# Two constant streams per unit on TensorE in a cross attention of a two-layer decoder

## The chip, the cores and the metric

The kernel runs on all eight cores of one Trainium2 chip. Each core computes 8 of the 64 sequences and talks to no other core. The metric is the device time of the slowest core in microseconds (us), lower is better. A core has five engines with queues of their own, kept in step by semaphores: TensorE (PE, its weight loads PEld), VectorE (DVE), ScalarE (ACT), GpSimd (POOL) and SyncE (SP), which only issues DMAs here. TensorE's clock has two levels in the rows of this case, 1.2 GHz (written 0.50) and 2.4 GHz (written 1.00).

## The reference

A decoder of two layers on x (64 sequences of 128 positions, width 128), float32, with a layer norm after each residual:

```python
x = _layernorm(x + causal_attention_with_alibi(x))         # 16 heads of 8
x = _layernorm(x + masked_cross_attention(x, ctx_1024))
x = _layernorm(x + experts_top2_of_8(x))
x = _layernorm(x + state_space_block_and_memory(x))
x = _layernorm(x + cross_attention(x, ctx_1024))           # the stage of the change
x = _layernorm(x + experts_grouped_top2_of_8(x))

# cross_attention, 16 heads of 8, 128 queries, 77 keys:
logits = einsum('bhqd,bhkd->bhqk', query, key_) / sqrt(8)
attn = softmax(logits, axis=-1)
out = einsum('bhqk,bhkd->bhqd', attn, value)
return concat(out) @ Wo + bo
```

## The kernel before, in words

The six stages follow one another, each in a block of its own with a hand-written queue per engine. One function, `attention_phase`, makes both the causal attention at the start (`causal=True`, tiles named `ca_...`) and the cross attention behind the state-space stage (`causal=False`, tiles named `xa_...`). It treats 8 sequences in two groups of four. A unit is four of the 16 heads of one sequence, so a sequence has 4 units, a group 16, and the stage 32 (`LAST`). Each engine runs the same count of steps; a step does pieces of several units that lie at different points of the pipeline.

What happens to unit n:

- PE, `score_pair` (L350, L355): queries by keys for two units at once, into one of four PSUM tiles `scores`. In the causal stage each of the two units first gets the mask, a matmul of `ident16` with `causal16` repeated four times, 128x512 in bf16 (L350).
- DVE, `maxima` (L518): the negative maximum over the keys.
- ACT, `exps` (L452): four exponentials into `probs` (two buffers), which also give the row sums. It signals `exped`.
- PE, `turn` (L364): four transposes of `probs` against a float32 identity into the one PSUM tile `pT`. It signals `turned`.
- DVE, `copy_turned` (L525): `pT` into `probsT` (eight buffers). It signals `copied`.
- PE, `weigh_values` (L375): one quarter of probabilities by values of the sequence before, into `sums`.

Once a sequence: the inverse sums are transposed (L383), ACT copies them (L460), DVE multiplies (L541), PE projects out (L391, L392), DVE adds x and takes statistics (L547, L549). During the first group the projections of the second group's queries, keys and values are set between the units (L322 to L332, by the list `tiles`); ACT evicts queries (L436), DVE keys (L498), and POOL splits them into parts for f16 (L622, L625). During the stage ACT and POOL also split the weights of the experts (L2123, L2130).

PE's queue for one step t is, in this order: `turn(t-1)`; at even t `score_pair(t+2)`; `weigh_values`, with L383 in the last quarter; a projection, if one is listed; at every fourth step `project_out`. `turn(n)` waits for `exped` of unit n and for `copied` of unit n-1, since `pT` has one buffer. The exponentials of unit n wait for `turned` of unit n-2.

Of the kernel before, what the change touches and what calls it, by code (L numbers as in the profile page):

```python
# [29 lines left out]
B, T, D = BATCH // CORES, 128, 128  # L30
# [78 lines left out]
def after(eng, sem, count):  # L109


    if not isinstance(count, int) or count > 0:
        eng.wait_ge(sem, count)
# [27 lines left out]
def aggregate(nc, dve, at, stats, mv, halves, stat, parts, aggr, count=G):  # L141


    diff, square, m2 = (halves[:, i, :] for i in range(3))
    dve.wait_ge(stat, count * at + count)
    nc.vector.tensor_tensor(diff, stats[:, :, 1], stats[:, :, 4], ALU.subtract).then_inc(parts, 1)
    nc.vector.tensor_tensor(m2, stats[:, :, 2], stats[:, :, 5], ALU.add).then_inc(parts, 1)
    dve.wait_ge(parts, 4 * at + 2)
    nc.vector.scalar_tensor_tensor(mv[:, :, 0], diff, 0.5, stats[:, :, 4], ALU.mult, ALU.add).then_inc(parts, 1)
    nc.vector.scalar_tensor_tensor(square, diff, 0.25, diff, ALU.mult, ALU.mult).then_inc(parts, 1)  # L150
    dve.wait_ge(parts, 4 * at + 4)
    nc.vector.scalar_tensor_tensor(mv[:, :, 1], m2, 1.0 / D, square, ALU.mult, ALU.add).then_inc(aggr, 1)


def attention_phase(nc, phases, x, weights, const, streams, causal, first_loads, last_loads, needs, split, narrow=None, x_loaded=None):
# [10 lines left out]
    HG = H // 4  # L166
# [5 lines left out]
    with ExitStack() as stack:  # L172
# [30 lines left out]
        pT = s.ps("pT", [128, 512])  # L203
# [27 lines left out]
        copied = s.sem("copied")  # L231
# [59 lines left out]
        with nc.Block() as block:  # L291
# [15 lines left out]
            def _(pe):  # L307
# [50 lines left out]

                def turn(n):

                    pe.wait_ge(exped, n + 1)
                    after(pe, copied, n)
                    for hg in range(HG):
                        last = nc.tensor.transpose(pT[0:kn, T * hg:T * hg + T], probs[:, n % 2, hg, :], const["ident"][:])  # L364
                    last.then_inc(turned, 1)
# [28 lines left out]
                def step(t):  # L394

                    g, u = t // UNITS, t % UNITS
                    if 0 <= t - 1 < LAST:
                        turn(t - 1)
                    if t % 2 == 0 and t + 2 < LAST:
                        score_pair(t + 2)  # L400
                    if 0 <= t - 5 < LAST:
                        weigh_values((t - 5) // 4, (t - 5) % 4)
                        if (t - 5) % 4 == 3:
                            turn_inverses((t - 5) // 4)
                    if g + 1 < NG and u in at_step:
                        project(g + 1, (g + 1) % 2, at_step[u])
                    if t % 4 == 3 and 11 <= t < LAST + 11:
                        project_out(t // 4 - 2)
# [74 lines left out]
            def _(dve):  # L483
# [74 lines left out]
                def step(t):  # L558

                    g, u = t // UNITS, t % UNITS  # L560
                    if t + 1 < LAST:
                        maxima(t + 1)
                    if 0 <= t - 1 < LAST:
                        copy_turned(t - 1)
                    if g + 1 < NG and u - 1 in at_step:
                        evict_k(g + 1, (g + 1) % 2, at_step[u - 1])
                    if t % 4 == 1 and 5 <= t < LAST + 5:
                        invert(t // 4 - 1)
                    if t % 4 == 2 and 10 <= t < LAST + 10:
                        normalise(t // 4 - 2, t // 4 % 2)  # L570
                    if t % 4 == 0 and 12 <= t < LAST + 12:
                        if x_loaded is not None and t == 12:
                            dve.wait_ge(x_loaded, 16)
                        add_x(t // 4 - 3, (t // 4 - 3) % G)
                    if u == 9 and g >= 1:
                        aggregate(nc, dve, g - 1, stats, mv, halves, stat, parts, aggr)
                    if g >= 1 and g < NG and 11 <= u < 11 + G:
                        norm(g - 1, (u - 11,))
                    if g == NG and u == 11:
                        norm(g - 1, range(G))  # L580
# [83 lines left out]
def masked_xattn_phase(nc, phases, x, weights, const, streams):  # L664
# [6 lines left out]
    with ExitStack() as stack:  # L671
# [42 lines left out]
        with nc.Block() as block:  # L714
# [77 lines left out]
            def _(dve):  # L792
                weights.wait(dve)

                def statistics(norm, i, src):

                    for b in range(G):
                        dve.wait_ge(summed[norm], i + 1 if norm == 1 else G * i + b + 1)
                        nc.vector.bn_stats(stats[:, i, b, :], src[:, i, b, :]).then_inc(stat[norm], 1)
                    aggregate(nc, dve, i, stats[:, i], mv[:, i], halves[:, i], stat[norm], parts[norm], aggr[norm])  # L800
# [90 lines left out]
def moe_phase(nc, phases, x, weights, split_weights, const, grouped, out=None, stored=None):  # L891
# [16 lines left out]
    with ExitStack() as stack:  # L908
# [48 lines left out]
        with nc.Block() as block:  # L957
# [176 lines left out]
            def _(dve):  # L1134
# [128 lines left out]
                def statistics(g, slot):  # L1263

                    dve.wait_ge(added, E * g + E)
                    for b in range(G):
                        nc.vector.bn_stats(stats[:, b, :], acc[:, slot, b, :]).then_inc(stat, 1)
                    aggregate(nc, dve, g, stats, mv, halves, stat, parts, aggr)
# [1047 lines left out]
```

## Time and profile before

| what | us |
|---|---|
| median of 3 runs | 773.02 |
| the runs | 773.02, 789.12, 770.0 |
| the profiled execution | 771.65 |
| its span on the slowest core (core 5) | 769.8 |
| spans of the eight cores | 763.2 to 769.8 |

The span runs from the first to the last instruction of a core; some 2 us lie around it. Times in the rows below are counted from the start of the span. A busy PE need not be at its peak, since the ends of matmuls are modelled. "Idle before" in brackets at the end of a row is the time the engine waited, and for whom.

### The profile page before, as it was taken

To read this page: it belongs to the slowest core of one execution; us is meant where nothing else is said; L and a number is where in the kernel's file an instruction comes from. 1 tells how busy PE (TensorE), PEld (TensorE's weight loads), DVE (VectorE), ACT (ScalarE), POOL (GpSimd) and SP (SyncE) were. 2 spreads that over 40 slices of the span, in tenths; PEclk is the share of its full clock that TensorE was granted. 3 is DMA by queue.
4 is the path that set the end of the run, shared out by engine and by line. 5 is a ranking of instruction groups with operands and counts; after the bars stand their busy time and mean duration, and the time that the engine had idled before them with its cause. 6 is when DMAs were issued, how large, how long until landed. Compare 5 with 4: busy or idle time off the path is not lost. (4 is left out here: it accounts for less than half of the span.)

```text
span 769.8 us, 11304 instructions; the slowest of 8 cores (763.2 to 769.8 us)
## 1 busy us (share of the span) xinstructions
PE 559.5 (73%) x3464; PEld 359.6 (47%) x3464; DVE 563.1 (73%) x1034; ACT 415.9 (54%) x1217; POOL 392.9 (51%) x338
## 2 busy tenths in 40 slices
PE   3688865329897466677777868584766689969895
PEld 1344535215465234455555546463543446535563
DVE  2667854665787127999999999999957555747986
ACT  1468923117454448677676767653413677617452
POOL 3446222213343318878897877959516461403452
PEclk9789955659999658999999999987886695559998
DMA  7750001000000053542706254242000000000000
GB/s 174 199 171 2 1 2 33 0 1 1 1 1 1 28 134 113 194 115 107 220 4 218 40 181 103 118 104 117 0 1 17 2 1 1 1 1 1 1 16 15
DMA packets 20183, 46.98 MB, mean 61 GB/s; under 512 B 6318, under 2 KB 9471, under 8 KB 19354
## 3 DMA queue, kind: packets, MB, share of 16 engines
q1 hardware_dynamic: 20122, 46.25, 20.2%
q8 instruction: 28, 0.46, 0.2%
q14 instruction: 33, 0.27, 0.1%
HBM read 45.46 MB, written 0.79 MB: 60 GB/s over the span
## 5 line engine op out<-in xcount | busy, mean ns | idle before, releaser
L2005 POOL TENSOR_TENSOR ss_push<-ss_b_all,ss_drive 128x1024 f32<-128x1024 f32 x64 | 150.5, 2354 | 25.8 <-DVE ss_drive L1481 25.1
L1879 DVE TENSOR_TENSOR_SCAN ss_state_ps<-ss_decay_ps,ss_push 128x512 f32<-128x512 f32 x128 | 150.7, 1218 | 17.4 <-ACT ss_decay_ps L1757 8.8
L1757 ACT ACTIVATE ss_decay_ps<-ss_delta,ss_neg_a 128x254 f32<-128x254 f32 x256 | 107.9, 463 | 47.1 <-DVE ss_state_ps L1879 43.9
L1890 DVE TENSOR_TENSOR ss_part<-ss_state_ps,ss_c_all 128x1024 f32<-128x1024 f32 x64 | 78.3, 1224 | 2.2
L1572 PE MATMUL ss_y_ps<-ss_folded_part,w_first_ident 128*128 128x256 f32 x128 | 45.8, 441 | 45.9 <-POOL ss_folded_part L2017 45.7
L1576 PE MATMUL ss_y_ps<-ss_part,w_first_ident 128*128 128x256 f32 x256 | 74.1, 417 | 0.0
L2017 POOL TENSOR_TENSOR ss_folded_part<-ss_part 128x256 f32<-128x256 f32 x64 | 46.8, 731 | 45.6 <-DVE ss_part L1890 45.6
L1576 PEld LDWEIGHTS ss_y_ps<-ss_part,w_first_ident 128*128 128x128 f32 x256 | 54.5, 213 | 9.1
L1342 POOL TENSOR_TENSOR em_hid_low<-em_hid,em_hid_high 128x512 f16<-128x512 f32 x24 | 27.7, 1159 | 52.4 <-ACT em_hid_high L1105 51.9
L1572 PEld LDWEIGHTS ss_y_ps<-ss_folded_part,w_first_ident 128*128 128x128 f32 x128 | 21.5, 201 | 61.9 <-POOL ss_folded_part L2017 58.7
L452 ACT ACTIVATE ca_probs<-ca_scores,ca_neg_max 128x128 f32<-128x128 f32 x128 | 45.7, 400 | 8.3 <-DVE ca_neg_max L518 8.0
L1342 POOL TENSOR_TENSOR gm_hid_low<-gm_hid,gm_hid_high 128x512 f16<-128x512 f32 x24 | 27.9, 1164 | 42.9 <-ACT gm_hid_high L1105 42.4
L452 ACT ACTIVATE xa_probs<-xa_scores,xa_neg_max 128x77 f32<-128x77 f32 x128 | 40.1, 349 | 7.0 <-DVE xa_neg_max L518 6.3
L525 DVE COPY xa_probsT<-xa_pT 77x512 f32<-77x512 f32 x32 | 21.9, 686 | 29.3 <-PE xa_pT L364 29.3
L1231 DVE SCALAR_TENSOR_TENSOR em_hid<-em_up_ps,w_moe_d_up_b,em_act_gate 128x512 f32<-128x512 f32 x32 | 23.8, 747 | 20.7 <-ACT em_act_gate L1097 12.1
L364 PE MATMUL xa_pT<-w_first_ident,xa_probs 128*77 128x128 f32 x128 | 30.8, 387 | 7.6 <-ACT xa_probs L452 5.1
L525 DVE COPY ca_probsT<-ca_pT 128x512 f32<-128x512 f32 x32 | 22.0, 688 | 17.8 <-PE ca_pT L364 17.7
L1097 ACT ACTIVATE em_act_gate<-em_gate_ps,w_moe_d_gate_b 128x512 f32<-128x512 f32 x32 | 22.0, 689 | 23.4 <-PE em_gate_ps L975 21.4
L622 POOL TENSOR_TENSOR ca_high<-ca_full,w_first_head_rows 128x512 f16<-128x512 f32 x12 | 13.3, 1109 | 35.1 <-ACT ca_full L436 18.5
L364 PEld LDWEIGHTS xa_pT<-w_first_ident,xa_probs 128*77 128x77 f32 x128 | 23.3, 220 | 16.7 <-ACT xa_probs L452 12.3
L364 PE MATMUL ca_pT<-w_first_ident,ca_probs 128*128 128x128 f32 x128 | 23.2, 311 | 10.6 <-ACT ca_probs L452 6.3
L452 ACT ACTIVATION_READ_ACCUMULATOR ca_probs<-ca_scores,ca_neg_max 128x1 f32 x128 | 30.6, 239 | 0.0
(413 smaller groups left out, 1573.7 us busy)
## 6 DMA issues: line engine op xcount, KB each, us to landing
ss_b_all<-bc_dram SPq DMA_DIRECT2D x32, 512.0 KB, 9.9
ss_c_all<-bc_dram SPq DMA_DIRECT2D x32, 512.0 KB, 10.1
w_moe_d_gate<-d_gate SPq DMA_DIRECT2D x1, 1024.0 KB
w_moe_d_up<-d_up SPq DMA_DIRECT2D x1, 1024.0 KB
w_moe_d_down<-d_down SPq DMA_DIRECT2D x1, 1024.0 KB
w_moe_e_gate<-e_gate SPq DMA_DIRECT2D x1, 1024.0 KB, 7.3
w_moe_e_up<-e_up SPq DMA_DIRECT2D x1, 1024.0 KB, 10.3
w_moe_e_down<-e_down SPq DMA_DIRECT2D x1, 1024.0 KB, 11.8
```

The source lines that it names most:

```text
L364: last = nc.tensor.transpose(pT[0:kn, T * hg:T * hg + T], probs[:, n % 2, hg, :], const["ident"][:])
L452: last = nc.scalar.activation(probs[:, u % 2, hg, :], scores[:, n % SCORES, kn * hg:kn * hg + kn], ACT.Exp, bias=neg_max[:, n % SCORES, hg ...
L525: nc.vector.tensor_copy(probsT[:, n % TURNED, :], pT[0:kn, :]).then_inc(copied, 1)
L1231: ins = nc.vector.scalar_tensor_tensor(hid[:, k % 4, :], up_ps[:, k % 2, :], w["up_b"][:, k:k + 1], act_gate[:, k % 2, :], ALU.add, ALU.mult)
L1342: nc.gpsimd.tensor_tensor(hid_low[:, k % SLOTS, :], hid[:, k % 4, :], hid_high[:, k % SLOTS, :], ALU.subtract).then_inc(hid_low_pool, 1)
L1572: last = nc.tensor.matmul(y_ps[:, h, 0:N], const["ident"][:], folded_part[:, (folds(g, u) - 1) % 2, :], start=False, stop=False)
L1576: last = nc.tensor.matmul(y_ps[:, h, 0:N], const["ident"][:], part[:, u % PARTS, i, :], start=False, stop=u == UNITS - 1 and i == CH - 1)
L1757: last = nc.scalar.activation(seq(decay_at(n)[:, i, :]), seq(delta[:, slot, h, :]), ACT.Exp, scale=neg_a[:, h, CH * c + i:CH * c + i + 1])
L1879: nc.vector.tensor_tensor_scan(flat(state_ps[:, n % SLOTS]), flat(decay_at(n)), flat(push_all[:, n % PUSHES]), 0.0, ALU.mult, ALU.add).the ...
L1890: nc.vector.tensor_tensor(part[:, first:first + 2], state_ps[:], rows, ALU.mult).then_inc(weighted, 1)
L2005: nc.gpsimd.tensor_tensor(push_all[:, first:first + 2], rows, drive[:, slot].unsqueeze(2).to_broadcast([128, 2, CH, N]), ALU.mult).then_in ...
L2017: nc.gpsimd.tensor_tensor(folded_part[:, k % 2, :], part[:, u % PARTS, 0, :], part[:, u % PARTS, 1, :], ALU.add).then_inc(part_folded, 1)
```

## The change

In the cross attention (not in the causal one) each `turn` first runs two matmuls of 512 columns on constant bf16 tiles: `ident16` as weights, `causal16` repeated four times as the moving operand. They write `pT`, and the transposes that follow overwrite it. So that they may write it, the wait for the copy of the unit before stands first; the wait for the exponentials follows the two matmuls. The result is unchanged. In the causal stage only the two waits change places.

```diff
--- before.py
+++ after.py
@@ -150,6 +150,12 @@
     nc.vector.scalar_tensor_tensor(square, diff, 0.25, diff, ALU.mult, ALU.mult).then_inc(parts, 1)
     dve.wait_ge(parts, 4 * at + 4)
     nc.vector.scalar_tensor_tensor(mv[:, :, 1], m2, 1.0 / D, square, ALU.mult, ALU.add).then_inc(aggr, 1)
+
+
+def keep_warm(nc, const, out, count):
+
+    for _ in range(count):
+        nc.tensor.matmul(out, const["ident16"][:], const["causal16"][:].unsqueeze(1).to_broadcast([128, 4, T]), start=True, stop=True)
 
 
 def attention_phase(nc, phases, x, weights, const, streams, causal, first_loads, last_loads, needs, split, narrow=None, x_loaded=None):
@@ -358,8 +364,10 @@
 
                 def turn(n):
 
+                    after(pe, copied, n)
+                    if not causal:
+                        keep_warm(nc, const, pT[:].rearrange("p (h t) -> p h t", h=HG), 2)
                     pe.wait_ge(exped, n + 1)
-                    after(pe, copied, n)
                     for hg in range(HG):
                         last = nc.tensor.transpose(pT[0:kn, T * hg:T * hg + T], probs[:, n % 2, hg, :], const["ident"][:])
                     last.then_inc(turned, 1)
```

## Rows read from the trace of the kernel before

**Rows 1.** The page: its first line, and the strips of 40 slices, in tenths.

```profile
span 769.8 us, 11304 instructions; the slowest of 8 cores (763.2 to 769.8 us)
...
PE   3688865329897466677777868584766689969895
...
PEclk9789955659999658999999999987886695559998
```

**Rows 2.** Stretches (from:to) of ca and xa: length, busy time by engine, granted clock.

```profile
core 5: us, PE busy (x) PEld busy (x) DVE busy (x) ACT busy (x) POOL busy (x), PEclk, DMA share, GB/s
28.50:41.10 12.60, 11.19 (x50) 5.92 (x50) 6.00 (x10) 8.60 (x43) 2.19 (x2) 0.50 0.48 109
51.30:72.10 20.80, 18.19 (x168) 10.20 (x167) 15.48 (x27) 15.23 (x71) 14.57 (x15) 1.00 0.01 5
72.10:99.10 27.00, 21.90 (x262) 12.93 (x260) 24.35 (x54) 23.89 (x125) 10.74 (x11) 1.00 0.01 2
600.50:611.10 10.60, 9.24 (x42) 5.59 (x41) 5.49 (x11) 8.59 (x48) 2.95 (x4) 0.50 0.00 1
611.10:624.70 13.60, 10.06 (x106) 5.46 (x104) 9.04 (x18) 10.23 (x53) 8.02 (x9) 1.00 0.01 1
639.20:648.40 9.20, 8.87 (x73) 5.58 (x75) 5.36 (x13) 6.32 (x35) 0.00 (x0) 0.50 0.01 3
```

**Rows 3.** Timeline of xa at 1.2 GHz: start, length, engine, instructions.

```profile
642.33 1.14 PE L364 MATMUL xa_pT<-w_first_ident,xa_probs 128*77 128x128 f32 x4 [0.33 <-ACT xa_probs L452]
...
643.50 0.69 DVE L525 COPY xa_probsT<-xa_pT 77x512 f32<-77x512 f32 x1 [0.56 <-PE xa_pT L364]
...
643.77 0.66 PE L375 MATMUL xa_sums<-xa_probsT,xa_v 77*32 77x128 f32 x8
...
644.36 1.14 PE L364 MATMUL xa_pT<-w_first_ident,xa_probs 128*77 128x128 f32 x4
...
646.01 0.79 PE L391 MATMUL xa_sums<-xa_out_bias,w_first_ones_row 1*128 1x128 f32 x2
...
647.32 1.06 PE L364 MATMUL xa_pT<-w_first_ident,xa_probs 128*77 128x128 f32 x4
```

**Rows 4.** Timeline of DVE in xa: some of its 32 copies out of pT.

```profile
603.02 0.69 DVE L525 COPY xa_probsT<-xa_pT 77x512 f32<-77x512 f32 x1 [1.83 <-PE xa_pT L364]
...
611.68 0.69 DVE L525 COPY xa_probsT<-xa_pT 77x512 f32<-77x512 f32 x1 [1.07 <-PE xa_pT L364]
...
625.92 0.69 DVE L525 COPY xa_probsT<-xa_pT 77x512 f32<-77x512 f32 x1 [0.45 <-PE xa_pT L364]
...
639.23 0.69 DVE L525 COPY xa_probsT<-xa_pT 77x512 f32<-77x512 f32 x1 [1.81 <-PE xa_pT L364]
...
676.60 0.69 DVE L525 COPY xa_probsT<-xa_pT 77x512 f32<-77x512 f32 x1 [2.20 <-PE xa_pT L364]
```

**Rows 5.** Timeline of xa at 2.4 GHz.

```profile
616.15 0.66 PE L364 MATMUL xa_pT<-w_first_ident,xa_probs 128*77 128x128 f32 x4 [1.06 <-ACT xa_probs L452]
...
616.74 0.43 PE L375 MATMUL xa_sums<-xa_probsT,xa_v 77*32 77x128 f32 x8
...
616.85 0.69 DVE L525 COPY xa_probsT<-xa_pT 77x512 f32<-77x512 f32 x1 [1.25 <-PE xa_pT L364]
...
628.31 0.48 PE L391 MATMUL xa_sums<-xa_out_bias,w_first_ones_row 1*128 1x128 f32 x2
...
629.04 0.60 PE L364 MATMUL xa_pT<-w_first_ident,xa_probs 128*77 128x128 f32 x4
```

**Rows 6.** Timeline of PE in ca at 2.4 GHz: masks, then scores.

```profile
71.92 0.59 PE L350 MATMUL ca_scores<-r_causal,r_ident 128*128 128x512 bf16 x2
72.45 0.40 PE L355 MATMUL ca_scores<-ca_k,ca_q 27*128 27x128 f16 x8
```

**Rows 7.** Timeline of PE at the start of the experts' stage, 1.2 GHz.

```profile
691.71 0.63 PE L975 MATMUL gm_gate_ps<-gm_xT,e_gate_low 128*128 128x512 f16 x1
692.14 0.63 PE L973 MATMUL gm_up_ps<-gm_xT,e_up_high 128*128 128x512 f16 x1
```

## The prediction

> **What bounds the kernel now.** I read the page first: the span, and in the strip of slices the granted clock of TensorE, which stands at 5 tenths in the slices from 635 to 693 us, while the strip of PE's busy time reads 9, 9 and 6 there [rows 1]. The first two of these lie in the second half of the cross attention behind the state-space stage (tiles named xa). So I cut that stage and its sibling, the causal attention at the start (tiles named ca, same code), into stretches with one clock each [rows 2]. Look at PE busy and PEclk together. In xa, 639.2 to 648.4 us, PE is busy 8.87 of 9.20 us at 0.50, that is 1.2 GHz, while ACT has 6.32 and DVE 5.36: TensorE at its lower level is the bound. In the ca stretches PE is busy 0.81 to 0.87 of the time at 1.00 (2.4 GHz). The loop is the same but for one thing: in ca a pair of scores begins with two bf16 matmuls of 512 columns of the causal mask, so one such stream per unit.
>
> Then the timelines, for the pace of a unit. Two queues meet in the single tile pT: four transposes into it (L364), DVE's copy out of it (L525), then the next four transposes. At 1.2 GHz the copy starts 1.17 us after the first transpose, takes 0.69, and the next turn starts 0.17 later: 2.03 us a unit [rows 3]. The fourth unit of a sequence also has the output projection ahead of its turn, and PE alone then sets the pace. The copies give the whole: 16 units of the second group from 639.23 to 676.60, 37.4 us [rows 4], of which the first sequence of four is the 9.20 us of [rows 2]. I work with the slowest core, core 5.
>
> At 2.4 GHz the same turn has its copy after 0.70 us instead of 1.17 [rows 5]. The first group (603.02 to 639.23) has projections between the units; there the clock alternates, and at 2.4 GHz PE still idles, e.g. 1.06 us until ACT's exponentials [rows 5], because ACT must first evict the projected queries.
>
> **The change part by part.** Added: 2 matmuls of 128x512 bf16 with their weight loads in each of 32 units, 64 in all, on PE, written into pT ahead of the transposes, which overwrite it. No DMA, no work on another engine, nothing in the causal stage but the order of two waits that both stood ahead of the same transposes: nothing. Moved: in xa, the wait for the copy of the unit before now stands ahead of the streams, the wait for the exponentials behind them. So the streams can begin only when pT is free. They cost nothing where the exponentials of this unit come later than streams after that copy, and their full length where pT was what the turn waited for. Queued behind them on PE are the transposes, then scores and sums of the same step; DVE's copy waits for the transposes.
>
> Price of a pair of streams: at 2.4 GHz the pair of mask matmuls holds PE for 0.53 us (71.92 to 72.45) [rows 6]. I take that, the same operands and type. At 1.2 GHz such widths follow one another every 0.43 us, 0.86 a pair, and half of that, 0.43, is the lower bound at 2.4 GHz [rows 7]; the upper is 0.59, the recorded time of the mask pair [rows 6].
>
> Which clock? The nearest row is the ca stage: with half as many streams per unit it holds 1.00 for 48 us at a stretch (51.3 to 99.1), over units with and without projections, and with PE idle in between [rows 2]. The xa half that lacks them holds 0.50 though PE is hardly idle. I take 2.4 GHz for the second group; the other end is 1.2 GHz throughout (a rival).
>
> The Trainium skill has a rule that speaks against this: "TensorE: Matmul & The Clock Gate", section "A second HAM failure mode: psum-queue depth-cycling", says that short idle times of TensorE between groups of matmuls, one per PSUM buffer cycled, are frequent enough to make the clock go back and forth between its two levels. By it the streams would warm only part of the units. The ca rows, 1.00 with idle PE between the groups, do not show that here; what it would give is the third rival.
>
> *Second group, at 2.4 GHz.* The loop through pT becomes: restart 0.17, streams 0.53, transposes to copy 0.70, copy 0.69 = 2.09 us. That is no faster than the 2.03 at 1.2 GHz: what the clock gives back in the transposes the streams take again. The gain lies in what PE does beside the loop. Sums (0.43 from first start to last end, against 0.66 [rows 3, 5]) and scores now fit behind the copy, and the output projection ahead of the fourth turn, 1.31 us from 646.01 to the turn at 647.32 [rows 3], becomes 0.73 (628.31 to 629.04) [rows 5]. PE from the turn before: transposes 0.59, sums up to 0.43, projection 0.73 = 1.75, against the copy's path 0.70 + 0.69 + 0.17 = 1.56: some 0.15 over. So four units take 4 x 2.09 + 0.15 = 8.5 us against 9.2. With 0.43 for the pair it is 8.1; with 0.59, 8.8. ACT (6.3 of 9.2 us) and DVE (5.4) stay below that [rows 2]. The last two sequences also carry the layer norm of the first group on DVE and the run-out; I keep their present surplus (37.4 - 4 x 9.2 = 0.6). Group: 4 x 8.5 + 0.6 = 34.6, a gain of 2.8; bounds 1.6 and 4.4.
>
> *First group.* (a) The cold start, 603.0 to 611.7: copies 2.2 us apart at 1.2 GHz [rows 2, 4]. The streams cost up to 0.86 in each unit until the clock rises. In ca it was still 1.2 GHz until 41.1 us, with streams among the units; in xa it rises at 611.1 now [rows 2]. I take two units with the full 0.86 and a rise some 4 us earlier that gives 0.7 back: +1.0; bounds 0 and +2.6 (four units at 0.86, less what ACT's lateness hides). (b) 611.7 to 625.9, already at 2.4 GHz: 14.2 us for 6 units, 2.4 a unit, against 2.09 for the loop with streams; the waits for ACT cover them (1.06 us free ahead of the turn at 616.15 [rows 5]). Where a key projection sits in the same step they are not covered: +0.3; bounds 0 and +1.5. (c) 625.9 to 639.2, partly at 1.2 GHz: 13.3 us for 5 units, 2.66 a unit. At the 2.4 a unit of (b) it is 12.0: -1.2; bounds -1.5 and 0. Together +0.1.
>
> *Run-out and what follows.* After the last turn come sums, one inverse, one output projection and the norm. Part may still run at 2.4 GHz: -0.3 (sums 0.23 shorter, a little of the rest). The experts' stage that follows starts at 1.2 GHz now, and I leave it so.
>
> Sum: -2.8 + 0.1 - 0.3 = -3.0 us. The profiled execution took 771.65 us (span 769.8), the median of the three runs is 773.02 with one high at 789.12. Against 771.65: 768.65, rounded 768.5; bounds of the terms: 771.65 - 4.4 - 1.5 - 0.3 = 765.5 and 771.65 - 1.6 + 2.6 + 1.5 = 774. What follows when each guess is as bad as it can be stays within 1% of now, and this measurement tells about 2% from no change.
>
> **The rivals.**
> *It stays at 1.2 GHz.* The streams are 0.86 us of extra work on an engine busy 8.87 of 9.20 us. A sequence of the second group takes 9.2 + 4 x 0.86 = 12.6, less the 0.3 idle: 12.3, +3.1 each, +12.6 for four. In the first group 16 x 0.86 = 13.8, of which the idle PE time there (3.5 of the 13.6 us from 611.1, 1.4 us in the cold start [rows 2], together 5) hides a third: +8. Time 771.65 + 20.6 = 792, slower than before. It decides if the clock never rises in the second group. For it: 8.87 of 9.20 busy did not raise it. Against: the ca rows. 5 in 100.
>
> *The streams are hidden nowhere and the beside-work was hidden already*: each pass of the loop takes the 2.15 of the dearer pair, the PE order puts part of the sums behind the streams, and first-group term (b) takes its upper end. Then four units take some 9.1 and the time is 772 to 774: no change at all. For it: 2.09 against 2.03 in the loop. 22 in 100.
>
> *The clock goes back and forth.* Half the sequences of the second group at 8.5, half at 12.3: mean 10.4, +1.2 each, +4.8; first group +2: 778. For it: the first group alternates now. Against: ca. 8 in 100.
>
> *More comes back than I count*: PE has the second stream under the exponentials, pairs at 0.43, and the first group runs at the 2.1 of the loop: 10 units x 0.3 + 4.4 = 7.4 less, 764. 15 in 100.
>
> **How the numbers follow.** The forecast case (765.5 to 771) has 50 in 100, the first rival 5, the second 22, the third 8, the fourth 15. The range leaves out the first rival and the outer part of the others, and allows for executions that differ by 1.5 us (770.0 to 771.65 among the low ones): 761 to 778. Only the first rival is beyond 2% (788.5), with a little of the third: slower 0.06; faster by 2% (below 757.6) would need over four times the gain: 0.03; within, 0.91.
>
> **What would show it.** In the changed profile: PEclk 1.00 for 640 to 675 us; four transposes in 0.6 us instead of 1.1; L525 copies in the second group 2.1 us apart, four in 8.5; the pairs of streams directly after the copy's end, with the transposes directly behind them in the second group (not waiting for ACT) and behind a wait for ACT in the first. If copies come 1.7 us apart, the streams are off the loop and I have put them in the wrong place; if 3 us apart at 0.50, the clock did not follow. Wrong, too, if the following experts' stage moves by more than 2 us.

## The result, and the profile after

| | before | after |
|---|---|---|
| median of 18 runs, us | 774.05 | 767.69 |
| lowest to highest, us | 770.0 to 790.16 | 764.91 to 775.62 |
| the profiled execution, us | 771.65 | 764.91 |

The ratio is 0.9944, 95% interval 0.9924 to 0.9965: about 4.3 us faster (2.7 to 5.9), within the 2% bound. The forecast was 768.5. Ratios here and below leave disturbed runs out on both sides, so they are not the quotients of the medians.

The page of the changed kernel, the lines that answer to [rows 1]: the clock strip now reads 9 in the slices from 610 to 668 us, where it read 5 from 635 on.

```profile
span 763.1 us, 11401 instructions; the slowest of 8 cores (759.0 to 763.1 us)
...
PE   4688764439896477687878878685656799869895
...
PEclk9899955659999658998999999988895899959999
```

The stretches of the stage on its slowest core, core 6, cut where the clock changes and at the copies out of pT, as in [rows 2]; in this kernel's rows the line numbers are eight higher than before (L533 is the copy out of pT, L372 the four transposes), and L158 is the streams. The columns are length, busy time of PE, PEld, DVE, ACT and POOL, and the granted clock.

```profile
core 6: us, PE busy (x) PEld busy (x) DVE busy (x) ACT busy (x) POOL busy (x), PEclk, DMA share, GB/s
598.50:603.50 5.00, 4.97 (x30) 2.99 (x31) 2.32 (x5) 3.98 (x25) 0.00 (x0) 0.50 0.00 0
603.50:635.50 32.00, 29.14 (x273) 16.81 (x272) 19.75 (x43) 25.21 (x129) 20.38 (x22) 1.00 0.01 2
635.50:643.00 7.50, 6.90 (x84) 4.22 (x79) 5.33 (x14) 6.31 (x35) 0.00 (x0) 1.00 0.00 1
643.00:650.50 7.50, 6.89 (x83) 4.22 (x81) 5.34 (x13) 6.21 (x35) 0.00 (x0) 1.00 0.01 2
650.50:658.40 7.90, 7.09 (x87) 4.35 (x86) 6.96 (x20) 5.80 (x34) 4.18 (x5) 1.00 0.00 0
658.40:670.10 11.70, 8.91 (x69) 5.28 (x69) 7.32 (x16) 4.17 (x25) 5.14 (x5) 0.78 0.01 2
```

The clock is up 5 us after the first scores, stays up through both groups, and falls inside the last sequence of four units. A sequence takes 7.5 us where it took 9.2 [rows 2]; the last takes 11.7 where it took 10.0.

From the starts of the copies out of pT on all eight cores (means; the first group runs from the first copy to the sixteenth, a sequence over the next four): first group 36.7 us before, 33.3 after; sequences of the second group 9.2, 9.1, 9.1 and 10.0 before, 7.5, 7.5, 7.9 and 11.8 after; from the last copy to the experts' first transpose 11.4 and 10.9. The experts' stage after that is the same (76.4). So the stage is 6.6 us shorter in these two executions, as their times are (6.7), which is more than the interval of the ratio holds (2.7 to 5.9); they are among the low ones of either kernel. The work ahead of it, from the last copy of the causal stage to the first instruction of this one, took 478.6 to 484.2 us in the profiles of twelve kernels that all leave it as it is, which is where single executions differ.

One pass of the loop through pT, timeline of core 6 (start, length, engine, instructions), to be read beside [rows 3, 5]:

```profile
644.81 0.69 DVE L533 COPY xa_probsT<-xa_pT 77x512 f32<-77x512 f32 x1 [0.23 <-PE xa_pT L372]
...
645.55 0.60 PE L158 MATMUL xa_pT<-r_causal,r_ident 128*128 128x512 bf16 x2 [0.43 <-DVE xa_probsT L533]
...
645.99 0.60 PE L372 MATMUL xa_pT<-w_first_ident,xa_probs 128*77 128x128 f32 x4
...
646.63 0.69 DVE L533 COPY xa_probsT<-xa_pT 77x512 f32<-77x512 f32 x1 [0.33 <-PE xa_pT L372]
```

Copy to streams 0.74, the pair of streams 0.44, transposes to the next copy 0.64: 1.82 us. PE waits for DVE's copy and then runs streams and transposes without a gap: the exponentials are done long before, so here the streams stand in the loop in full.

### The profile page after: what moved, and what is told of

It reads as the page before. It is cut to its first block and busy times, and to the rows that moved or that the text cites. A ratio compares the mean times of both kernels' runs of the same rounds, so it can differ in the third digit from the quotient of the medians.

```text
span 763.1 us, 11401 instructions; the slowest of 8 cores (759.0 to 763.1 us)
## 1 busy us (share of the span) xinstructions
PE 555.8 (73%) x3528; PEld 358.1 (47%) x3528; DVE 563.4 (74%) x1034; ACT 414.9 (54%) x1217; POOL 392.7 (51%) x338
## 5 line engine op out<-in xcount | busy, mean ns | idle before, releaser
L1887 DVE TENSOR_TENSOR_SCAN ss_state_ps<-ss_decay_ps,ss_push 128x512 f32<-128x512 f32 x128 | 150.9, 1219 | 19.5 <-ACT ss_decay_ps L1765 10.9
L533 DVE COPY xa_probsT<-xa_pT 77x512 f32<-77x512 f32 x32 | 21.9, 685 | 23.6 <-PE xa_pT L372 23.5
L533 DVE COPY ca_probsT<-ca_pT 128x512 f32<-128x512 f32 x32 | 22.0, 689 | 14.5 <-PE ca_pT L372 14.4
L1237 DVE TENSOR_TENSOR gm_hid<-gm_up_ps,gm_act_gate 128x512 f32<-128x512 f32 x32 | 21.8, 687 | 11.2 <-PE gm_up_ps L983 8.3
L372 PE MATMUL ca_pT<-w_first_ident,ca_probs 128*128 128x128 f32 x128 | 21.2, 291 | 11.3 <-ACT ca_probs L460 7.6
L460 ACT ACTIVATION_READ_ACCUMULATOR xa_probs<-xa_scores,xa_neg_max 128x1 f32 x128 | 29.3, 229 | 0.0
```

The lines of the kernel that those rows point to most:

```text
L460: last = nc.scalar.activation(probs[:, u % 2, hg, :], scores[:, n % SCORES, kn * hg:kn * hg + kn], ACT.Exp, bias=neg_max[:, n % SCORES, hg ...
L533: nc.vector.tensor_copy(probsT[:, n % TURNED, :], pT[0:kn, :]).then_inc(copied, 1)
L1887: nc.vector.tensor_tensor_scan(flat(state_ps[:, n % SLOTS]), flat(decay_at(n)), flat(push_all[:, n % PUSHES]), 0.0, ALU.mult, ALU.add).the ...
```

## The experiments

Each was timed against the kernel before on the same chip. Groups and sequences are means over eight cores, worked out from the copies. Where the interval of a ratio overlaps that of the change, as it does for e1_order, e2_one, e6_pool_only, e7_late and e8_second, the ratio alone does not tell the two apart, and the reading rests on clocks and sequences.

| run | ratio, 95% interval | first group | sequences of the second group |
|---|---|---|---|
| before | 1 | 36.7 | 9.2, 9.1, 9.1, 10.0 |
| the change | 0.9944 (0.9924 to 0.9965) | 33.3 | 7.5, 7.5, 7.9, 11.8 |
| e1_order | 0.9976 (0.9931 to 1.0021) | 37.0 | 9.3, 9.1, 9.1, 9.9 |
| e2_one | 0.9863 (0.9794 to 0.9931) | 32.0 | 6.9, 6.7, 7.4, 11.1 |
| e3_scores | 0.9880 (0.9838 to 0.9921) | 31.9 | 7.2, 7.0, 7.5, 10.4 |
| e4_pool | 0.9841 (0.9789 to 0.9894) | 33.3 | 7.5, 7.5, 7.8, 7.5 |
| e5_both | 0.9805 (0.9753 to 0.9856) | 32.0 | 6.9, 6.7, 7.4, 6.8 |
| e6_pool_only | 0.9992 (0.9960 to 1.0023) | 37.4 | 9.2, 9.1, 9.1, 9.1 |
| e7_late | 0.9977 (0.9936 to 1.0018) | 37.0 | 7.8, 7.8, 8.0, 10.9 |
| e8_second | 0.9989 (0.9955 to 1.0022) | 36.8 | 8.9, 7.5, 7.9, 12.0 |
| e9_four | 1.0053 (1.0013 to 1.0093) | 39.3 | 9.3, 9.3, 9.3, 9.3 |
| e10_both_stages | 0.9823 (0.9773 to 0.9873) | 32.0 | 6.9, 6.7, 7.4, 6.8 |

**e1_order: the order of the waits alone.**

```diff
                     after(pe, copied, n)
-                    if not causal:
-                        keep_warm(nc, const, pT[:].rearrange("p (h t) -> p h t", h=HG), 2)
                     pe.wait_ge(exped, n + 1)
```

> The two waits in their new order, without the streams. Theory A (the streams hold the clock at 2.4 GHz and that is the whole gain): as the kernel before, ratio 0.998 to 1.002, granted clock 0.50 in the second group, 9.1 to 9.2 us per sequence of four units there. Theory B (the order of the waits gives the gain, the clock only follows): ratio about 0.994, sequences of 7.5 to 8.5 us.

The windows of its slowest core, first group, then the first and last sequence of the second:

```profile
603.50:639.90 36.40, 30.34 (x242) 17.95 (x243) 21.01 (x44) 26.69 (x139) 20.40 (x22) 0.78 0.01 1
639.90:649.20 9.30, 8.88 (x75) 5.62 (x75) 5.41 (x14) 6.32 (x35) 0.00 (x0) 0.50 0.01 3
...
667.30:677.20 9.90, 8.56 (x65) 5.33 (x67) 6.86 (x15) 4.07 (x25) 4.45 (x4) 0.50 0.00 1
```

Clock (third column from the end) and sequences are those of the kernel before. The order gives nothing; the streams give the clock. Theory B is out. What it is in a stream that does it, its 512 columns or its type, was not tested.

**e2_one and e3_scores: one stream per unit, in pT or elsewhere.**

```diff
-                        keep_warm(nc, const, pT[:].rearrange("p (h t) -> p h t", h=HG), 2)
+                        keep_warm(nc, const, pT[:].rearrange("p (h t) -> p h t", h=HG), 1)
```

> One stream per unit in place of two, same place. Theory A, if one stream per unit holds the clock as it does in the causal stage: clock 1.00 in the second group, the loop through pT 1.82 - 0.22 = 1.60 us, sequences of 6.7 to 6.9 us in place of 7.5, ratio to the kernel before 0.989 to 0.992, so some 3 us under the changed kernel. Theory A2 (two streams are needed): the clock goes back and forth or stays at 0.50, sequences of 8 to 10 us, ratio 0.996 to 1.005.

e3_scores has none in `turn`, and in `score_pair`, where the causal stage has its masks:

```diff
+                    else:
+                        for m in (n, n + 1):
+                            keep_warm(nc, const, scores[:, m % SCORES, :].rearrange("p (h t) -> p h t", h=HG), 1)
```

> One stream per unit, but written into the scores tiles ahead of the scores, as the causal stage does it, and none into pT: the streams stand outside the loop through pT. Theory A (the place doesn't matter for the clock, only for the price): clock 1.00, loop 1.38 us, ACT's exponentials become the bound, sequences of 6.6 to 7.0 us, ratio 0.988 to 0.992. Theory C (the streams must fill the wait for the exponentials to hold the clock): clock 0.50 in the second group, sequences over 9 us, ratio 0.998 to 1.008.

The windows of the first and last sequence of the second group, first of e2_one:

```profile
636.10:642.90 6.80, 6.20 (x77) 3.77 (x75) 5.33 (x13) 6.22 (x37) 0.00 (x0) 1.00 0.02 4
...
657.10:668.20 11.10, 8.53 (x61) 5.16 (x57) 7.30 (x16) 4.18 (x25) 5.14 (x5) 0.62 0.01 2
```

and of e3_scores:

```profile
637.50:644.70 7.20, 6.05 (x75) 3.70 (x73) 5.37 (x14) 6.34 (x37) 0.00 (x0) 1.00 0.01 3
...
659.20:669.60 10.40, 6.85 (x63) 4.37 (x61) 7.35 (x16) 4.18 (x25) 5.16 (x5) 0.73 0.01 2
```

With one stream the clock reads 1.00 as well, wherever it is written, until the last sequence; A2 and C are out. Taking one out of the loop gives back 0.7 to 0.8 us a sequence. In e2_one PE still waits for DVE's copy and not for ACT, with copies 1.6 us apart inside a sequence. Taking the other out as well (e3) gives nothing more: PE now waits for ACT's exponentials, 0.9 us in the second sequence (core 6). That sequence of 7.0 us is ACT's 6.2 of work and 0.8 of waiting for PE's transposed inverse (L392 there), against 0.5 in e2_one. So ACT is the bound, a little above what I expected.

**e9_four: the price in the loop.** The same line with 4 in place of 2.

> Four streams per unit in place of two. If the loop through pT carries every stream at its back-to-back price at 2.4 GHz (copy to stream 0.74, streams 0.43 a pair, transposes to copy 0.64 us), a unit of the second group takes 2.25 us and a sequence 9.0 to 9.3 us at clock 1.00, as long as the kernel before took at 0.50 without streams: ratio 0.999 to 1.006. If part of the streams is hidden there, sequences of 8 to 8.5 us, ratio 0.995 to 0.998.

The windows of the first and last sequence of its second group, slowest core:

```profile
645.50:654.80 9.30, 8.69 (x93) 5.07 (x90) 5.41 (x14) 6.53 (x35) 0.00 (x0) 1.00 0.00 1
...
673.30:682.60 9.30, 8.39 (x82) 4.83 (x81) 6.23 (x15) 4.18 (x25) 3.89 (x4) 1.00 0.00 1
```

9.3 us against 7.5: 0.43 us per unit for a second pair, at 2.4 GHz throughout. Every stream in pT counts in full there. Four of them eat all that the clock gives in the second group (37.1 us against 37.4 before), and the first takes 39.3 us against 36.7; the kernel is slower than before by 0.13 to 0.93%.

**e7_late: the streams behind the wait for the exponentials.**

```diff
+                    pe.wait_ge(exped, n + 1)
                     after(pe, copied, n)
                     if not causal:
                         keep_warm(nc, const, pT[:].rearrange("p (h t) -> p h t", h=HG), 2)
-                    pe.wait_ge(exped, n + 1)
```

> The changed kernel with the two streams behind the wait for the exponentials in place of ahead of it. Theory (in the first group the streams are hidden in the wait for ACT, in the second they stand in the loop through pT, where DVE's copy is the later of the two releases): second group as before the move, sequences of 7.5 us; first group longer by 0.44 us for each of the 4 to 7 units that wait for ACT, 35 to 36.5 us in place of 33.3; ratio 0.997 to 0.999. Rival (the streams are not hidden in the first group either): no change, ratio 0.994.

The second group is nearly the same (7.8 against 7.5). The first takes 37.0 us in place of 33.3, but not for the expected reason alone: its mean clock on the slowest core is 0.90. On that core and six others the clock rose 7.0 to 7.4 us after the first copy, where it rose after 1.0 to 2.0 us in the changed kernel. The window of that group on its slowest core:

```profile
603.80:641.10 37.30, 33.09 (x274) 18.63 (x275) 20.77 (x44) 26.16 (x134) 20.38 (x22) 0.90 0.01 1
```

On core 6, where it rose after 0.8 us, the first group took 34.8 us: some 1.5 us is the part that the wait for ACT had hidden, and the other cores' 2.5 us more go with the later clock.

**e8_second: streams in the second group alone.** `if not causal and n >= UNITS:`

> The changed kernel with the streams in the second group alone. If each group's gain is its own: first group 36.7 us as in the kernel before with the clock going back and forth, second group 7.5 us a sequence from its second sequence on, ratio 0.997 to 0.999. If the clock, once lost at the end of the first group, is not won back by streams in a loop that is already full, the second group keeps 0.50 and its sequences take 12 us, ratio 1.01 or more.

The windows of its slowest core, first group and the next two sequences:

```profile
603.80:640.20 36.40, 30.34 (x242) 17.93 (x243) 21.02 (x44) 26.66 (x139) 20.41 (x22) 0.78 0.00 1
640.20:648.80 8.60, 7.99 (x83) 4.86 (x85) 5.36 (x13) 6.47 (x35) 0.00 (x0) 0.85 0.01 3
648.80:656.30 7.50, 6.89 (x81) 4.21 (x81) 5.36 (x13) 6.22 (x35) 0.00 (x0) 1.00 0.01 2
```

The clock, at 0.50 at the end of the first group, is won back in the first sequence (mean 0.85) and the next take 7.5. The first group's 3.4 us are gone, so they come from its own streams. What is left, some 1 us from the copies, is too little for this measurement to show.

**e4_pool, e6_pool_only, e5_both: the last sequence.** In the changed kernel DVE normalises the first group (L563) while POOL splits expert weights (L2138). Timeline of core 6 there:

```profile
659.05 4.49 POOL L2138 TENSOR_TENSOR e_down_low<-w_moe_e_down,e_down_high 128x512 f16<-128x512 f32 x4
...
661.46 1.05 DVE L542 COPY xa_wide<-xa_inverse 128x128 f32<-128x128 f32 x1
...
662.43 1.19 DVE L563 TENSOR_SCALAR r_x<-xa_r,xa_mv,xa_rstd 128x128 f32<-128x128 f32 x1
663.54 0.47 DVE L526 TENSOR_REDUCE xa_neg_max<-xa_scores 128x4 f32<-128x308 f32 x1
663.93 0.67 DVE L533 COPY xa_probsT<-xa_pT 77x512 f32<-77x512 f32 x1
664.04 0.33 ACT L460 ACTIVATE xa_probs<-xa_scores,xa_neg_max 128x77 f32<-128x77 f32 x1 [2.00 <-DVE xa_neg_max L526]
...
664.66 0.77 PE L158 MATMUL xa_pT<-r_causal,r_ident 128*128 128x512 bf16 x2 [1.94 <-DVE xa_probsT L533]
664.73 0.33 DVE L563 TENSOR_SCALAR r_x<-xa_r,xa_mv,xa_rstd 128x128 f32<-128x128 f32 x1
...
668.10 1.06 PE L158 MATMUL xa_pT<-r_causal,r_ident 128*128 128x512 bf16 x2
```

A copy of 1.05 us (L542) and a norm of 1.19 keep the maxima and the copy out of pT back; ACT waits 2.00 us, PE 1.94, the clock falls at 665, and the next pair of streams takes 1.06 us. The four units of this sequence took 2.24 and 3.33 us up to there, then 2.39 and 3.73, against 1.82 three times and 2.06 in the first: 1.9 us were lost before the clock fell and 2.2 after. With POOL done at 663.54, the next norm takes 0.33 us. e4_pool moves POOL's work into the time in which POOL waited:

```diff
+                    ahead = 0 if causal else split.chunks - 2
+                    if is_at(g, 1):
+                        for n in range(split.chunks // 2, ahead):
+                            split.low(pool, n)
                     if not is_at(g, 0):
                         inverse_deviation(g - 1)
...
                     if is_at(g, 1):
-                        for n in range(split.chunks // 2, split.chunks):
+                        for n in range(max(ahead, split.chunks // 2), split.chunks):
```

> The changed kernel, with most of POOL's splits of expert weights moved ahead of the first group's inverse deviation, where POOL waited, so that they no longer run beside DVE's layer norm. Theory D (the last sequence takes 11.8 us because DVE's norm instructions run 0.8 to 1.25 us each beside POOL and hold up maxima and copies, until the clock falls): norms 0.33 us each, last sequence 8 to 9 us, clock 1.00 to the last turn, ratio 0.989 to 0.991. Theory E (the last sequence is long because of the run-out alone): last sequence 11 us or more, ratio 0.994 as the changed kernel.

The norms as a group of instructions, of the changed kernel (650 to 672 us):

```profile
L563 DVE TENSOR_SCALAR r_x<-xa_r,xa_mv,xa_rstd 128x128 f32<-128x128 f32 x4 | 3.6, 894 | 0.0
```

and of e4_pool (662 to 680 us; count, busy us, mean ns):

```profile
L563 DVE TENSOR_SCALAR r_x<-xa_r,xa_mv,xa_rstd 128x128 f32<-128x128 f32 x4 | 2.3, 563 | 0.0
```

The windows of e4_pool's last two sequences:

```profile
661.90:669.80 7.90, 7.09 (x86) 4.36 (x85) 6.93 (x20) 5.83 (x34) 3.75 (x4) 1.00 0.00 0
669.80:677.30 7.50, 6.63 (x71) 3.97 (x69) 5.31 (x15) 4.08 (x25) 0.00 (x0) 1.00 0.02 3
```

Three of the four norms now take 0.33 us (the first, beside POOL's last two splits, still 1.25), the clock holds, and the last sequence falls from 11.8 to 7.5 us. Theory D stands, and its 0.989 to 0.991 lies at the upper end of the measured ratio (0.9789 to 0.9894) or above it. e6_pool_only is the same move without streams:

> The kernel before with POOL's splits moved ahead, no stream. Theory D with the clock (the long norms cost much only because the clock falls with them and the streams turn dear): without streams the clock is 0.50 anyway, PE stays the bound, the last sequence goes from 9.95 to 9.1 to 9.4 us, ratio 0.998 to 1.000. Rival (the splits beside the norms are a loss of their own, whatever the clock): last sequence 8 us or less, ratio 0.994 to 0.996.

The windows of its last two sequences:

```profile
664.20:673.30 9.10, 8.81 (x73) 5.56 (x75) 6.99 (x19) 5.80 (x34) 3.90 (x4) 0.50 0.01 2
673.30:682.40 9.10, 8.53 (x66) 5.34 (x69) 5.35 (x14) 4.06 (x25) 0.00 (x0) 0.50 0.00 1
```

Its last sequence goes from 10.0 to 9.1, no more: at 0.50 PE is the bound. In this sequence the same move is worth 4.3 us with the streams and 0.9 without. e5_both has the move and one stream per unit:

> One stream per unit and POOL's splits moved ahead, together. If the two gains stand on different terms (the loop through pT, and DVE's norm in the last sequences), they add: first group 32.0 us, sequences 6.9, 6.7, 7.1 and 6.8 us, clock 1.00 to the last turn, ratio to the kernel before 0.979 to 0.983. If one stream is too little when the units come closer together, the clock falls before the last sequence as it did with one stream alone (54.6 us of 2.4 GHz): last sequence 9 to 11 us, ratio 0.984 to 0.987.

The windows of the first and last sequence of its second group:

```profile
636.70:643.60 6.90, 6.29 (x81) 3.86 (x77) 5.38 (x14) 6.32 (x37) 3.53 (x4) 1.00 0.02 4
...
657.70:664.50 6.80, 5.52 (x61) 3.40 (x57) 5.15 (x15) 4.07 (x25) 0.00 (x0) 1.00 0.02 4
```

The two add: from the first copy to the last the stage takes 68.0 us in the changed kernel, 64.1 in e2_one, 63.7 in e4_pool and 59.9 here. It beats both kernels: 759.6 us median, 1.4 to 2.5% under the kernel before.

**e10_both_stages: the move in the causal stage too.** e5_both with `ahead = split.chunks - 2` for both stages.

> One stream per unit with POOL's splits moved ahead in the causal attention too, which has the same splits, the same layer norm and a last sequence of 10.4 us against 7.3 for its second. If the cause there is the same, its norms take 0.33 us in place of 0.6 to 1.2, its last sequence 8 to 8.5 us, and the time falls another 2 us: ratio 0.976 to 0.980. If the causal stage's last sequence is long for another reason (it has longer exponentials and its own run-out), no change there: ratio 0.980 to 0.982.

The last sequence of the causal stage fell from 9.8 us in e5_both to 7.3, more than expected, yet the time did not follow: the interval overlaps e5_both's. In its profile the work between the two attention stages took 483.4 us against 479.5 in e5_both's, within the range that it shows anyway; that execution, 764.82 us, is the longest of its six, of which four took 757.5 to 758.2. Whether the 2.5 us are given back there or hidden by that spread stays open.

## Why the prediction was right, and where it was not

*The clock* was the main step, and up to the last sequence it was right: 1.00 through both groups, by the ca stage's example. That the loops differ "but for one thing" was too strong, as ca also has 128 keys against 77; e2_one and e3_scores show that a stream a unit is enough here. e1_order gives the counter-proof: no streams, no clock.

In the first group of the changed kernel core 6 idled up to 0.93 us between groups of matmuls, and its clock stayed at 1.00. In the kernel before, the clock of core 5 fell in the first group at 624.7, beside idle times of 0.61 and 0.48 us. The rule of the Trainium skill that I weighed against the clock ("TensorE: Matmul & The Clock Gate", "A second HAM failure mode: psum-queue depth-cycling") is that short idle times between groups of matmuls make it go back and forth. The rows of the changed kernel do not bear it out; whether it is at work in the kernel before, no run here shows.

In the last sequence of the changed kernel the clock fell within 0.4 us of the end of the idle time of 1.94 us, on all eight cores. The length of one idle time does not settle it: with one stream a unit it fell on six of eight cores inside one of 1.05 us, while e3_scores held 1.00 through one of 1.36. What e4_pool shows is that without the jam it holds. The rows are core 6 of the changed kernel, core 5 of e2_one and core 6 of e3_scores:

```profile
611.00 1.13 PE L330 MATMUL xa_side<-xa_xT,w_xattn_c_wq 128*128 128x512 f32 x2 [0.93 <-DVE xa_full L506]
...
655.61 0.61 PE L158 MATMUL xa_pT<-r_causal,r_ident 128*128 128x512 bf16 x1 [1.05 <-DVE xa_probsT L533]
...
633.50 0.63 PE L373 MATMUL xa_pT<-w_first_ident,xa_probs 128*77 128x128 f32 x4 [1.36 <-ACT xa_probs L461]
```

*The price of the pair* was taken at 0.53 us with 0.43 as lower bound; it measured 0.44, and e9_four gives 0.43. The restart after the copy was 0.05, not 0.17: in [rows 3] PE was still at the sums then, at 2.4 GHz it waits for the copy. The copy came 0.64 after the first transpose, not 0.70. So the loop has 1.82 us, not 2.09, and four units 7.5, not 8.5, below even the lower bound of 8.1. (What the fourth unit has over, 1.75 less 1.56, is 0.19 and not 0.15; it measured 0.24.) Copies 1.7 us apart were my sign that the streams stand off the loop; at 1.82 they came close to it, yet the streams are in the loop, as e9_four shows. That ACT and DVE stay below was right for two streams; with none in the loop (e3_scores) ACT takes over, near 7.0.

*The surplus of the last sequences*, which I kept at 0.6 us, is the step that failed. The layer norm on DVE beside POOL's splits became the bound once PE was fast, and cost the clock with it: 11.8 us where my sum had 8.5 + 0.6. Both errors cancel: the second group took 34.7 us where I forecast 34.6, and that is luck.

*The first group*: forecast +0.1 us, measured -3.4 (core 5, on which I worked: -3.0). This is the term that was mis-sized, and with it the total: -6.6 us in the profiled stage against -3.0. The ratio's 2.7 to 5.9 us has the forecast 3.0 at its edge.

- (a) The start, forecast +1.0, was the largest miss: core 5 took 8.7 us for the four units before and 7.4 after, -1.2, outside the bounds of 0 and +2.6. The clock rose 1.0 us after the first copy, where it had taken 8.0, so at most two pairs ran at 1.2 GHz, and the first pair lay in PE's wait for the exponentials. By e7_late, the gain of the whole group would be about 1.5 us smaller if no stream were hidden in a wait for ACT.
- (b) The middle, +0.3: on core 5 the same six units took 14.2 us before and 14.3 after.
- (c) The end, -1.2: 13.3 became 11.5, -1.9, beyond the bound of -1.5.

*The run-out*, -0.3, measured -0.5. The experts' stage did not move, as said.

Of the rivals, "more comes back" was nearest: pairs at 0.43, and the first group at 2.2 us a unit, near the 2.1 it names; its 764 is what the profiled execution took (764.91). Its second stream under the exponentials is not what the second group shows. "Stays at 1.2 GHz" and "back and forth" did not occur; near "no change" is e9_four, with twice the streams.

## What to carry to other kernels

If a stage leaves TensorE at its lower clock while its queue is full, look in the same kernel for a stage that holds the upper one, and copy what differs; then take as few streams as hold it, because where they write the tile that the loop turns on, each one costs its full length. Fewer held it less firmly here: in the jam of the last sequence the clock fell earlier with one in pT (e2_one) than with two, on six of eight cores. Price what comes next before counting the gain: when the slow engine speeds up, the short jam on another one (here a norm beside GpSimd's work) becomes the bound, and the clock can go with it. A move that cannot be told from nothing alone can be worth half a per cent behind another.

## What the runs showed of the hardware

- A VectorE operation on 128x128 float32 in SBUF (L563) took 0.33 us by itself and, in the changed kernel, 0.80 to 1.25 us while GpSimd worked on 128x512 tiles; a copy of 128x128 in SBUF (L542) took 0.23 us (e4_pool) and 1.05. The maxima and the copies out of pT, which read PSUM, kept their 0.47 and 0.67 to 0.69 us beside it.
- A queue of transposes and small matmuls that was busy 8.87 of 9.20 us ran at 1.2 GHz; the same queue with one constant bf16 matmul of 512 columns in each unit ran at 2.4 GHz, busy 6.20 of 6.80 us (e2_one).
